# v from high and low parts in one-pass products, with the low part of x made by VectorE

### What does this kernel compute?

```python
h = layernorm(x)
q = rmsnorm(h @ wq.T + bq, qn); k = rmsnorm(h @ wk.T + bk, kn)
v = h @ wv.T + bv
allowed = (j <= i) & (i - j < 64)
x = x + softmax(where(allowed, q @ k.T / 4, -inf)) @ v @ wo.T + bo
h = layernorm(x); h_prev = h shifted by one token
xr = mu_r * h + (1 - mu_r) * h_prev; xk = mu_k * h + (1 - mu_k) * h_prev
x = x + sigmoid(xr @ Wr.T) * (relu(xk @ Wk.T) ** 2 @ Wv.T)
```

### What was edited?

`w_v` is split into a high and a low part at the start, as the weights of q, k and the feed-forward k are. v is made as q and k are, by three one-pass products for each half of the channels, with 256 columns each. `xT` is gone, with ScalarE's two copies to it a sequence. The subtraction that makes `xT_lo` goes from GpSimd to VectorE, which reads the PSUM bank in place of `xT`: half 0 ahead of the last `attended`, half 1 between `gate_kv` 0 and 1. The waits before new work goes into those banks now ask for `xT_lo`.

```diff
-        w_v = sb("w_v", [P, KT, D])
+        w_v_hi = sb("w_v_hi", [P, KT, D], FP32R)
+        w_v_lo = sb("w_v_lo", [P, KT, D], FP32R)
...
-        xT = sb("xT", [P, KT, L])
...
-                if lead:
-                    for k in range(KT):
-
-                        pool.wait_ge(xT_hi_ready, e.after(KT, k + 1))
-                        nc.gpsimd.tensor_tensor(xT_lo[:, k, :], xT[:, k, :], xT_hi[:, k, :].bitcast(FP32), ALU.subtract)\
-                            .then_inc(xT_lo_ready, 1)
...
                         if k == 0:
                             if past(count := e.after(TILES, 0)):
+                                act.wait_ge(qk_done, count)
                                 act.wait_ge(v_done, count)
-                        nc.scalar.activation(xT[:, k, :], bank_t[k][:, :], ACT.Copy).then_inc(xT_ready, 1)
-                        if k == 0:
-                            if past(count := e.after(TILES, 0)):
-                                act.wait_ge(qk_done, count)
                         nc.scalar.activation(xT_hi[:, k, :], bank_t[k][:, :], ACT.Copy).then_inc(xT_hi_ready, 1)
...
-            for w, w_hi, w_lo in ((w_qk, w_qk_hi, w_qk_lo), (w_k, w_k_hi, w_k_lo)):
+            for w, w_hi, w_lo in ((w_qk, w_qk_hi, w_qk_lo), (w_k, w_k_hi, w_k_lo), (w_v, w_v_hi, w_v_lo)):
...
+            def low_xT(e, k):
+
+                dve.wait_ge(xT_hi_ready, e.after(KT, k + 1))
+                nc.vector.tensor_tensor(xT_lo[:, k, :], bank_t[k][:, :], xT_hi[:, k, :].bitcast(FP32), ALU.subtract)\
+                    .then_inc(xT_lo_ready, 1)
...
+                    if lead and n == BANKS - 1:
+                        low_xT(e, 0)
                     if attend and n % 4 == 3:
                         attended(s, t)
                 if ffn:
                     gate_kv(g, 0)
+                if lead:
+                    low_xT(e, 1)
                 if ffn:
                     gate_kv(g, 1)
...
-                token_product(bank_p[1][:, 0:D], lambda k: xT[:, k, P * t:P * t + P], w_v, True, v_done)
+                for k in range(KT):
+                    for x_half, w_half in ((xT_hi, w_v_hi), (xT_hi, w_v_lo), (xT_lo, w_v_hi)):
+                        last = nc.tensor.matmul(
+                            bank_p[1][:, 0:D], x_half[:, k, P * t:P * t + P], w_half[:, k, :],
+                            start=(k == 0 and x_half is xT_hi and w_half is w_v_hi),
+                            stop=(k == KT - 1 and x_half is xT_lo))
+                last.then_inc(v_done, 1)
```

More of the change, by code:

```diff
@@ L149, in build @@
         xk = gate[:, :, :].rearrange("p (k a) d -> p k (a d)", k=KT)
-        w_qk, w_k = xT, xr[:, :, 0:D]
+        w_qk, w_k, w_v = x2T[:, :, 0:L], xr[:, :, 0:D], xr[:, :, D:2 * D]
         st1 = sb("st1", [P, TILES, 6])
@@ L185, in build @@
             "bo_ready", "mixed", "kvr_ready", "o_turned", "o_inverse", "o_normed", "oT_ready", "x1_ready")
-        xT_ready, sq_ready, v_ready, part0_ready, part1_ready, neg0_ready, neg1_ready = sems(
-            "xT_ready", "sq_ready", "v_ready", "part0_ready", "part1_ready", "neg0_ready", "neg1_ready")
+        sq_ready, v_ready, part0_ready, part1_ready, neg0_ready, neg1_ready = sems(
+            "sq_ready", "v_ready", "part0_ready", "part1_ready", "neg0_ready", "neg1_ready")
         x2T_ready, halves_ready, relu_ready, kact_ready, gate_ready, prob_ready = sems(
@@ L1074, in body @@
                         if front:
-                            pe.wait_ge(xT_hi_ready, f.after(KT, KT))
+                            pe.wait_ge(xT_lo_ready, f.after(KT, KT))
                         else:
```

### What does the profiler show before the change?

The page is one execution under the profiler, slowest core; times in us unless marked ns, Lnnn a source line. Parts: engine busy times, 40 slices in busy tenths (PEclk is TensorE's granted clock), DMA queues, the critical chain, the costliest instruction groups (busy, mean ns, idle before and its releaser), DMA issues.

```text
span 1749.5 us, 59028 instructions
## 1 busy us (share of the span) xinstructions
PE 1660.7 (95%) x22405; PEld 1220.1 (70%) x22405; DVE 1278.2 (73%) x2969; ACT 1172.1 (67%) x2209; POOL 885.0 (51%) x828
## 2 busy tenths in 40 slices
PE   1589999999999999999999999999999999999985
PEld 1457777777777777777777777777777777777664
DVE  3677777777777777777777778777777787777752
ACT  0457766667767666777666687766677776667743
POOL 5234546455555545555555555555555546455333
PEclk9799999999999999999999999999999999999997
DMA  2322234333223433323443323344332334433220
GB/s 66 95 74 70 80 102 110 104 94 91 81 80 107 110 99 99 86 78 84 111 110 99 99 74 85 90 111 111 96 90 79 87 96 110 111 87 95 63 67 25
DMA packets 265072, 157.70 MB, mean 90 GB/s; under 512 B 16034, under 2 KB 264611, under 8 KB 264868
## 3 DMA queue, kind: packets, MB, share of 16 engines
q1 hardware_dynamic: 264868, 154.47, 32.8%
HBM read 35.40 MB, written 16.78 MB: 30 GB/s over the span
## 4 chain that ended last, share of the span: by engine, by line
PE 93%; POOL 2%; DVE 2%; issue 1%; ACT 1%; DMA 0%; SPq 0%; POOLq 0%; DVEq 0%; ACTq 0%
PE bank_p L914 20%; PE bank_p L930 10%; PE bank_o L1016 10%; PE bank_s L990 9%; PE bank_s L996 7%; PE bank_o L914 7%; PE bank_t L1039 5%; PE bank_s L966 4%; PE bank_o L974 4%; PE bank_t L907 4%; PE bank_t L1032 4%; PE bank_s L974 3%; PE bank_o L966 3%; PE bank_p L903 2%; PE bank_s L1093 1%
## 5 line engine op out<-in xcount | busy, mean ns | idle before, releaser
L584 ACT ACTIVATE prob<-bank_s 128x512 f32<-128x512 f32 x512 | 305.1, 596 | 123.0 <-PE bank_s L996 119.8
L996 PEld LDWEIGHTS bank_s<-q_st,k_st 99*128 99x128 bf16 (+1 forms) x4096 | 188.5, 100 | 80.6 <-issue 27.7
L996 PE MATMUL bank_s<-q_st,k_st 99*128 99x64 bf16 (+1 forms) x4096 | 207.2, 194 | 0.0
L379 POOL TENSOR_TENSOR parts<-rest,parts 128x512 bf16<-128x512 f32 x128 | 150.6, 1177 | 105.1 <-ACT parts L524 105.1
L990 PE MATMUL bank_s<-mask_b,ident_b 128*128 128x512 bf16 x512 | 199.6, 390 | 4.3 <-DMA q_st<-neg_p 4.3
L453 ACT ACTIVATE v_own<-bank_p 128x256 f32<-128x256 f32 x128 | 48.4, 378 | 217.9 <-PE bank_p L914 217.1
L692 DVE TENSOR_REDUCE smax<-bank_s 128x4 f32<-128x512 f32 x256 | 166.3, 681 | 20.2 <-PE bank_s L974 20.2
L692 DVE TENSOR_REDUCE smax<-bank_o 128x4 f32<-128x512 f32 x256 | 166.3, 681 | 18.4 <-PE bank_o L974 18.4
L464 ACT ACTIVATE sq<-qk 128x512 f32<-128x512 f32 x128 | 152.1, 1188 | 7.9 <-DVE qk L671 6.4
L409 POOL TENSOR_SCALAR rstd<-mv 128x4 f32<-128x4 f32 x32 | 7.4, 230 | 294.9 <-DVE mv L658 294.9
L369 POOL TENSOR_SCALAR x_in<-x_in,mv,rstd 128x256 f32<-128x256 f32 x128 | 155.9, 1225 | 0.2 <-POOL rstd L411 0.2
(11 more groups left out here) (132 smaller groups left out, 4452.6 us busy)
## 6 DMA issues: line engine op xcount, KB each, us to landing
q_st<-parts SPq DMA_DIRECT2D x384, 128.0 KB, 2.5
k_st<-parts SPq DMA_DIRECT2D x384, 128.0 KB, 2.5
x_in<-x SPq DMA_DIRECT2D x32, 512.0 KB, 3.9
x<-x SPq DMA_DIRECT2D x32, 512.0 KB, 3.5
out<-x SPq DMA_DIRECT2D x32, 512.0 KB, 2.9
q_st<-neg_p SPq DMA_DIRECT2D x96, 16.0 KB, 2.1
xT<-wqkT SPq DMA_DIRECT2D x1, 512.0 KB
w_v<-wvT SPq DMA_DIRECT2D x1, 256.0 KB
```

Of the source, the lines that this page charges most:

```text
L379: nc.gpsimd.tensor_tensor(parts[:, 2, :, P * t:P * t + P], rest[t % 2][:, :, :], parts[:, 1, :, P * t:P * t + P], ALU.subtract).then_inc(p ...
L584: nc.scalar.activation(prob[n % 3][:, :, :].rearrange("p h q -> p (h q)"), bank_s[n % 2][:, :], ACT.Exp).then_inc(prob_ready, 1)
L996: last = nc.tensor.matmul(dst[P - (hi - lo):P, WINDOW * j:WINDOW * j + WINDOW], k[0:ROWS, h, lo:hi], q[0:ROWS, h, WINDOW * i:hi], start=Fa ...
```

### How long did it take before?

| | before |
|---|---|
| median of 3 runs | 1752.47 us |
| the profiled execution's own time | 1751.31 us |
| its span | 1749.5 us |
| TensorE, products busy | 1660.7 us (95%) |
| TensorE, weight loads busy | 1220.1 us (70%) |
| VectorE busy | 1278.2 us (73%) |
| ScalarE busy | 1172.1 us (67%) |
| GpSimd busy | 885.0 us (51%) |
| chain that ended last | TensorE 93%, GpSimd 2%, VectorE 2% |
| granted TensorE clock, mean | 0.984 |

### What was predicted before the run?

The prediction took TensorE to bound the kernel, with 93% of the chain of waits. Its terms, -18 us for v, +15 us for the subtractions and +1 us at the start, gave -2 us: 1750 us, range 1736 to 1770.

### Faster or slower?

Change in run time: +0.43%.

The changed kernel takes 1760.14 us (median of 14 runs, 1752.56 to 1769.37) against 1752.64 us for the kernel before (14 runs, 1749.07 to 1756.95): a ratio of 1.0043, 95% interval 1.0027 to 1.0059. It is slower, by 7.5 us, where 1750 us and more likely faster than slower had been forecast; 1760.14 us lies inside the stated range of 1736 to 1770 us, but the move went the other way. Its runs scatter over 17 us, those of before over 8 us. The profiled execution is one of the quicker ones: 1753.62 us, span 1751.8 us.

The account below looks back on a forecast made before the run.

Parts of the forecast that it names:

- the sum: Whole kernel: -18 + 15 + 1 = -2 us, near 1750 us, with both large terms uncertain by a third.
- v products: TensorE, each tile of v: six products of 0.12 us replace 0.86 us, saving 0.14 us a tile, 18 us in all.
- VectorE's subtractions: Ahead of the second gate product: two of about 0.69 us delay TensorE's last kv product, about 15 us in all.
- +1 us at the start: Before the loop: splitting w_v adds about 1 us.
- The way to slower that had been named: One-pass loads in v take 0.19 us, not 0.11: 0.28 us more a tile, ending near 1800 us; slower overall given 0.37.
- The copies that left ScalarE and the subtractions that left GpSimd: Work taken off ScalarE and GpSimd: claimed to be off the path, with no term in the total.

### Why was the prediction wrong?

**The step that failed: the sum has no term for the loading of instructions.** The forecast added -18 us for cheaper v products, +15 us for VectorE's subtractions and +1 us at the start, and put TensorE's own instructions at nothing. That missing term measured about 19 us, and it alone turned a faster kernel into a slower one.

**The main cause: where TensorE's loop lies among the blocks that its instructions are loaded in.** Six loads and products stand where four were, so the program in front of the loop grew by 48 instructions and the loop by 32, and its branch back (the jump from its end to its head) moved from instruction 5819 to 5899, across a block boundary: the loop now reaches into a thirteenth block of 256 instructions. The instruction queue moved 204 packets in place of 190, one more for each of 14 passes, and in the profiled execution 3 of 13 branches back waited 3.2 us with nothing else to wait for, with the granted clock at 0.50 behind one and at 0.72 behind another of them: 13.5 us in all. That this is the placement and not the work is shown three ways. The changed kernel with 176 idle instructions ahead of the loop (they wait for something long done), and the loop otherwise the same, took 1745.96 us in place of 1760.14 us, and so is faster than the kernel before (0.9973, 0.9961 to 0.9984). The kernel before with 80 of them ahead of its untouched loop, which puts its branch at 5899 too, took 1792.31 us in place of 1751.38. And the changed kernel waits at 13 of 13 branches when the branch stands some 11 instructions into the last block (1795.74 us), at 3 of 13 with some 59 (the change as it was), and at none with some 89, though the loop has 13 blocks in all three. (These places take the blocks to begin about 48 instructions earlier than the program alone says, which is worked out from the packet counts.) So in one and the same loop what counts is how far behind the last block boundary the branch stands. The place of the loop's head in its block moves along, but does not explain it: with 208 idle instructions the changed kernel has its head exactly one block of 256 further on than the kernel before (instructions 3173 and 2917), and all of its branches wait where the other's do not. That the loop's first block has to be loaded in that time is the reading that fits; no view shows the load itself.

The Trainium skill, Runtime: NRT & Kernel Launch, section "Instruction fetch mechanics", says that instructions come in blocks of 16 KiB (256 instructions), and that a taken branch to a block outside the two that are held has to fetch it before execution goes on. The packets of 16.4 KB here agree, and the waits of 3.2 us fit it; but 13 of 13 branches back of the kernel before, whose loop has 12 blocks, waited 0.2 us at most, which that sentence does not give.

**The v products: right.** It was forecast that a one-pass product of 256 columns takes 0.12 us and a tile of v 0.14 us less, 18 us in all. The products start 0.115 to 0.12 us apart; with them alone changed, a round took 50.73 us in place of 51.29, which is 0.14 us a tile. That kernel took 1738.87 us, 12.5 us less than before, although it pays 4.6 us where the loop is left. The way to slower that had been named, loads of 0.19 us that do not hide, did not happen. The copies that left ScalarE and the subtractions that left GpSimd were put at nothing; no run took them out alone, so what they bring is inside the cost of the subtractions below.

**VectorE's subtractions: the wrong wait, and too dear.** The forecast was 0.45 to 0.5 us a round, because TensorE's last `kv` product was said to wait for the second gate product. That was misread, in the description of the kernel ahead of the prediction as well. In the program that `kv` product shares its bank with the first one and waits for the first gate product only, which stands ahead of the second subtraction: the trace of the changed kernel has its load begin at 806.42 us, before the second gate product ended at 806.79. What is delayed is the last output product, whose input comes 0.6 us later than it would because of the first subtraction; the kernel before had 0.56 us between that input and the load, and now TensorE waits 0.18 us. With and without the subtractions on VectorE a round took 50.86 and 50.73 us: 0.13 us, 3.7 us over 28 rounds.

**A cost that was not seen: the start.** In the round of the first scores VectorE still writes constants into `k_st`, two writes of 3.47 us. In VectorE's order these now stand behind the subtractions, which wait for ScalarE. The second write began at 80.74 us in place of 76.03 in the kernel before, and TensorE waited 4.0 us for the first maxima, where before the change no such wait shows. Some of it was given back, since TensorE's waits for the low parts in the first rounds fell from 7.2 to 4.0 us. When the steady rounds begin, the whole change stands 3.6 us behind the products of v alone (186.39 against 182.80 us, both at the same placement); how that divides among the waits of the first rounds was not worked out. With the 3.7 us above it is 7.3 us at the end of the steady rounds; the medians of the two kernels are 7.1 us apart (1745.96 less 1738.87 us), where the forecast had 15 us for this side.

**The sum.** -18 + 15 + 1 us was forecast. The runs show about -17 for v with the splitting of `w_v` (-12.5, less the 4.6 us that this kernel pays where the loop is left), +7 for the subtractions, and about +19 for waiting on instructions (14.2 us between the change as it was and moved by 176 instructions, and the 5.0 us that the moved kernel pays at its loop's end): +9 us, where 7.5 us was measured; 1.3 us of the rest is that the kernel before took 1751.38 us beside these runs and 1752.64 us beside the change. That the forecast came within 10 us is luck: 8 us too much for the subtractions hid part of the 19 us that it put at nothing. The scatter of the runs goes with the cause: a wait with the clock behind it is 3 to 6 us, and the median run is 6.5 us slower than the profiled one, about as much as one or two waits more; that is not shown, since only the profiled run has a trace.

**What stays open.** With the branch at instruction 5899 in both, the kernel before waited at all 13 branches and the changed one at 3; which difference between the two loops makes that was not tried. With the loop moved by 60 or by 30 instructions, TensorE waited for the DMA of the row maxima in every pass, 0.8 us on average (11.1 and 11.8 us in 14 passes), and with 176 it did not; why is not shown.

### What carries over to other kernels?

A long loop can be loaded anew in every pass, as this one is (one block more in the loop made 14 packets more in 14 passes), so a change that adds instructions can lose at the branch back what it wins in the loop. Count the packets of the instruction queue before and after, and look for waits with no releaser at the first instruction of a pass; then move the loop with idle instructions ahead of it, and compare two versions only at placements free of such waits. In this kernel that alone was worth 50 us between the worst and the best place of one and the same loop (1795.74 and 1745.96 us).

### What did the runs show of the hardware that was not expected?

- 80 idle instructions that are executed once, while TensorE waits anyway, made a kernel 41 us slower (1751.38 to 1792.31 us).
- A loop whose branch back waits for nothing can still pay once where it is left: 2.72 and 3.12 us some 20 instructions behind the branch, where a block ends by the count above, 4.6 and 5.0 us with the lower clock behind it. The kernel before waits 0.35 us there.
- A wait of 3.2 us on TensorE was followed by a granted clock of 0.50 once, and by hardly any loss (granted clock 1.00, 5.9 us for the first stretch, as in any other round) another time.
- In float32r, 256 columns take half the time of 512 (0.115 to 0.12 against 0.23 us from start to start), with a weight load of 0.19 us in the records for each.
